# An eight-core transformer kernel: the head of layer 0 put in another order, two fills moved to GpSimd

## The chip, the cores and the metric

The kernel runs on all eight cores of one Trainium2 chip, one batch element per core, with no traffic between cores. The metric is device time in microseconds of the slowest core; a lower number is better. The kernel before has a median of 193.86 us. TensorE (PE) does matmuls, with weight loads shown apart as PEld; VectorE (DVE), ScalarE (ACT) and GpSimd (POOL) do elementwise work; SyncE (SP) issues nearly all DMAs. Each engine takes its instructions in the order in which the program gives them, and waits on semaphores.

## The reference

Each core computes, for one `x` of 1024 tokens by 128 features:

```python
x = x + layernorm(encoder(layernorm(x)))      # four encoder layers, D=128, 16 heads, hidden 512
x = x + layernorm(ffn(layernorm(x)))          # gated feed-forward, hidden 512

def encoder(x):
    x = sqrt(D) * x + sinusoidal_pos_emb      # added once
    for i in range(4):
        h = layernorm(x, ln1_s[i], ln1_b[i])
        q, k, v = h @ Wq + bq, h @ Wk + bk, h @ Wv + bv
        x = x + linear_attention(elu(q) + 1, elu(k) + 1, v) @ Wo + bo
        h = layernorm(x, ln2_s[i], ln2_b[i])
        x = x + relu(h @ W1 + b1) @ W2 + b2
    return layernorm(x, lnf_s, lnf_b)
```

All of it is float32. Linear attention sums `k^T v` over all tokens of the batch element, so no token's attention can end before the keys and values of the last token are there.

## The kernel before

**Tiles and segments.** The 1024 tokens are two tiles of 512, and four segments of 256 (segments 0 and 1 are the first tile, 2 and 3 the second). Activations are kept feature-major in `xc` (128 features by 1024 tokens). The input `xt` is token-major.

**Precision.** A float32 matmul is made of faster ones: a value is split into a high part (`hhi`, `whi`) and a low part (`hlo`, `wlo`), and the products high by high, high by low and low by high are summed in a PSUM bank. The "high products" of a segment are `pe_kv_hi` (L615, L616), the products with `hlo` are `pe_kv_lo` (L624); for the queries of a whole tile they are `pe_q_hi` (L640, L641) and `pe_q_lo` (L647).

**The head** is what happens until layer 0's attention. For each segment s:

- VectorE: statistics of the raw input (`dve_stats0` L222, `dve_aggregate0` L229). ScalarE: their reciprocal root (`act_rs0`, L418, L420). VectorE: the input norm (`dve_norm0`, L237) into `xn0`, which shares memory with `qp`.
- TensorE: transposes to feature-major (`pe_transpose0`, L565). VectorE: the position table `emb` is added (`dve_embed`, L244), which makes `xc`.
- ScalarE: square (`act_square`, L449). TensorE: a matmul with ones sums the squares over the features (`pe_var`, L601). ScalarE: Ln and Exp (`act_ln_var` L468, `act_rstd` L473) make the reciprocal root.
- VectorE: the product of `xc` and it is written twice, as high part `hhi` (`dve_hi`, L320) and as full value `hf` (`dve_full`, L330; for segment 3 in PSUM, L327). GpSimd subtracts (`lo`, L337) and makes `hlo`; for segment 3 VectorE does it.
- TensorE: keys and values, then queries. ScalarE and VectorE turn them into positive features (`act_key`, `act_value`, `act_q`, `dve_kp`, `dve_qp`), and TensorE sums keys times values over all segments (`pe_kvsum`, L657).

Beside that, layer 0's weights get the layernorm scale and bias folded in: ScalarE builds a diagonal matrix from the vectors `vec` (`act_folds0`, L428), TensorE multiplies (`pe_fold(0, 0)` for query, key and value, `pe_fold(0, 1)` for W1, L589), VectorE adds the biases `br` and writes `wall` (`dve_fold_add`, L297), ScalarE copies the high part to `whi` (`act_qkv_hi`, L434), GpSimd subtracts for `wlo` (`pool_qkv_lo`, L537). GpSimd's `plus` (L289) prepares the biases. The first queries of the second tile, `pe_q_hi(0, 1)`, wait for `dve_fold_add(0, 1)`, because they reuse its PSUM bank.

**Fills.** VectorE begins with four fills: both halves of `br` (896 columns), `hhi` and `hlo` (1024 columns). SyncE waits for a fill of `br` before it loads biases into that half; `load_bias(1)` stands ahead of the 2.8 MB load of `fw`.

**Fillers.** `pe_warm_up(n)` issues n matmuls of ones by ones into a bank that nobody reads (L559), each run as two passes. They keep TensorE working while it waits.

**What sets the order.** It is written out by hand: each engine has one block of calls, in which loops over l (the layers) have special cases for l == 0. Nothing reorders it. The places that the change touches are the start of the blocks of GpSimd, ScalarE, VectorE and TensorE, and one wait of SyncE.

Of the kernel before, what the change touches and what calls it, by code (L numbers as in the profile page):

```python
# [8 lines left out]
F32 = mybir.dt.float32  # L9
# [60 lines left out]
def encoder_ffn(nc, x, consts, embed, wpack, vecs, brow, fpack, out):  # L70
    with ExitStack() as ctx:
# [62 lines left out]
        emb_in = [sem(f"emb_in{t}") for t in range(TILES)]  # L134
        set_done, br_set, v_set, ones_set, f_const = sems("set_done br_set v_set ones_set f_const")
        bn0, ag0, ln0, rs0_done, xn0_done, t0_done = sems("bn0 ag0 ln0 rs0_done xn0_done t0_done")
# [911 lines left out]
        with nc.Block() as block:  # L1048
            @block.sync
            def _(sp):  # L1050
# [33 lines left out]
                load_weights(1)  # L1084
                sp.wait_ge(br_set, 2)
                load_bias(1)
# [10 lines left out]
            def _(pool):  # L1097
                pool.memset(ones[:, :], 1.0).then_inc(ones_set, 1)  # L1098
                pool_eye()
                pool.memset(v[:, :, D:D + 2], 1.0).then_inc(v_set, 1)  # L1100
                pool.memset(half_neg[:, :], -0.5)
# [3 lines left out]
                pool_qkv_lo(0)  # L1105
                folds(pool, 1)
                for l in range(L):
                    new = f_slots(l - 1) if l > 0 else ()
                    lo(pool, 2 * l, 0)
                    lo(pool, 2 * l, 1)  # L1110
                    lo(pool, 2 * l, 2)
                    pool_centre(l)
                    if l == 0:
                        pool_w1_lo(0)
                    pool_w2_lo(l)
                    pool_f_lo(new[2:])
                    pool_square(2 * l + 1, 2)
                    pool_square(2 * l + 1, 3)
                    lo(pool, 2 * l + 1, 0)
                    lo(pool, 2 * l + 1, 1)  # L1120
                    lo(pool, 2 * l + 1, 2)
                    lo(pool, 2 * l + 1, 3)
                    if l < L - 1:
                        pool_qkv_lo(l + 1)
                        pool_w1_lo(l + 1)
                        pool_f_lo(f_slots(l)[:2])
# [10 lines left out]
            def _(act):  # L1137
# [3 lines left out]
                act_rs0(0)  # L1141
                act_rs0(1)
                act_qkv_hi(0)
                act_square(0, 0)
                act_square(0, 1)
                act_ln_var(0, 0)
                for l in range(L):
                    act_rstd(2 * l, 0)
                    if l == 0:
                        act_rs0(2)  # L1150
                        act_rs0(3)
                    act_ln_var(2 * l, 1)
                    act_rstd(2 * l, 1)
                    if l == 0:
                        act_square(0, 2)
# [98 lines left out]
            def _(dve):  # L1254
                dve.memset(br[:, 0, :], 0.0).then_inc(br_set, 1)
                dve.memset(hhi[:, :].bitcast(F32), 1.0).then_inc(set_done, 1)
                dve.memset(hlo[:, :].bitcast(F32), 0.0).then_inc(set_done, 1)
                dve.memset(br[:, 1, :], 0.0).then_inc(br_set, 1)
                dve_stats0(0)
                dve_stats0(1)  # L1260
                dve_aggregate0(0)
                dve_aggregate0(1)
                dve_norm0(0)
                dve_norm0(1)
                dve_fold_add(0, 0)
                dve_embed(0)
                dve_embed(1)
                dve_stats0(2)
                dve_stats0(3)
                dve_aggregate0(2)  # L1270
                dve_aggregate0(3)
                dve_norm0(2)
                dve_norm0(3)
                for l in range(L):
                    new = f_slots(l - 1) if l >= 1 else ()
                    old = f_slots(l - 2) if l >= 2 else ()
                    if l > 0:
                        dve_add_ffn(l - 1, 2)
                        dve_row_sums(l)
                        dve_hi(2 * l, 0)  # L1280
                        dve_full(2 * l, 0)
                        dve_hi(2 * l, 1)
                        dve_add_ffn(l - 1, 3)
                        dve_full(2 * l, 1)
                        dve_low_max(old[2:3])
                    else:
                        dve_hi(0, 0)
                        dve_full(0, 0)
                        dve_embed(2)
                        dve_embed(3)  # L1290
                        dve_hi(0, 1)
                        dve_full(0, 1)
                    dve_hi(2 * l, 2)
# [97 lines left out]
            def _(pe):  # L1391
# [9 lines left out]
                pe_var(0, 1)  # L1401
                pe_warm_up(6, HEAD_WARM)
                pe_transpose0(2)
                pe_transpose0(3)
                for l in range(L):
                    if l == 0:
                        pe_kv_hi(0, 0)
                    pe_var(2 * l, 2)
                    if l > 0:
                        pe_kv_hi(l, 0)  # L1410
                    pe_kv_hi(l, 1)
                    pe_kv_lo(l, 0)
                    pe_var(2 * l, 3)
                    pe_kv_lo(l, 1)
                    if l == 0:
                        pe_q_hi(0, 0)
                        pe_q_lo(0, 0)
                        pe_fold(0, 1)
                    pe_kv_hi(l, 2)
# [107 lines left out]
```

## Time and profile before

| | value |
|---|---|
| median of 3 runs | 193.86 us (193.62 to 194.0) |
| the profiled execution | 195.4 us |
| its span, slowest core (core 4) | 193.7 us |
| spans of the eight cores | 190.4, 190.9, 190.2, 192.7, 193.7, 189.8, 193.1, 192.0 us |
| TensorE busy, core 4 | 176.4 us (91%) |
| VectorE / ScalarE / GpSimd busy | 144.5 (75%) / 127.0 (66%) / 71.9 us (37%) |
| mean granted clock, core 4 | 0.991 |

The span runs from the first to the last instruction of a core; the execution's own time has 1.7 us more around it. The profiled execution is 1.5 us above the median. TensorE is busy nearly throughout, but its busy time includes fillers and says little about which wait ends last in the head. That is read from single instructions in order of time.

### The profile page before, as it was taken

Reading aid. Unit: us, or ns where it says so; the run is one execution under the profiler, and the core shown is the slowest. Engines: PE = TensorE matmul, PEld = TensorE weight load, DVE = VectorE, ACT = ScalarE, POOL = GpSimd, SP = SyncE. Lnnn points to the kernel's source line nnn. Section 1 sums busy time; section 2 is a strip of 40 time slices with the busy share of each in tenths; the row PEclk is TensorE's granted clock in tenths of the full one; section 3 lists DMA queues with packets and bytes.
Section 4 is the critical chain, followed back from the end, with each engine's and each line's share of the span. In section 5 each row is a group of like instructions: output and inputs, shape, how many; then the busy total and the mean of one; then the engine's idle time right before and its main releaser. Section 6 shows DMA issues by size and latency. Waiting matters only on the chain.

```text
span 193.7 us, 3123 instructions; the slowest of 8 cores (189.8 to 193.7 us)
## 1 busy us (share of the span) xinstructions
PE 176.4 (91%) x980; PEld 145.7 (75%) x980; DVE 144.5 (75%) x370; ACT 127.0 (66%) x314; POOL 71.9 (37%) x96
## 2 busy tenths in 40 slices
PE   7799999999999999999999899998389789999970
PEld 7677878878878778878898669897257558888850
DVE  6575986997887989887989788979259565555264
ACT  2367576867777857777867776557072189998461
POOL 2354347375456376456386535000334120000020
PEclk9999999999999999999999999999879999999999
DMA  4999422000050000000000000000000000000012
GB/s 69 269 301 369 169 67 97 4 0 2 0 154 12 2 0 0 2 3 0 0 3 0 2 0 0 3 2 0 7 0 0 0 0 2 3 0 0 0 41 68
DMA packets 2905, 7.98 MB, mean 41 GB/s; under 512 B 452, under 2 KB 1220, under 8 KB 2760
## 3 DMA queue, kind: packets, MB, share of 16 engines
q1 hardware_dynamic: 2744, 7.75, 13.4%
q8 instruction: 9, 0.15, 0.3%
q10 hardware_dynamic: 144, 0.02, 0.1%
q14 instruction: 8, 0.07, 0.1%
HBM read 7.25 MB, written 0.52 MB: 40 GB/s over the span
## 4 chain that ended last, share of the span: by engine, by line
PE 62%; DVE 21%; ACT 7%; issue 4%; DMA 3%; POOL 0%; DVEq 0%; ACTq 0%
PE bank L878 8%; PE bank L601 8%; PE bank L881 8%; DVE alo L388 5%; PE bank L685 4%; PE bank L589 3%; PE bank L657 3%; PE bank L666 3%; DMA vec<-vecs 3%; PE bank L707 3%; PE bank L708 2%; PE bank L632 2%; PE bank L631 2%; PE bank L630 2%; PE bank L624 2%
## 5 line engine op out<-in xcount | busy, mean ns | idle before, releaser
L337 POOL TENSOR_TENSOR hlo<-hf,hhi 127x256 fp32r<-127x256 f32 x28 | 20.6, 740 | 14.9 <-DVE hf L330 14.0
L537 POOL TENSOR_TENSOR wlo<-wall,whi 128x512 fp32r<-128x512 f32 (+1 forms) x12 | 14.3, 1193 | 19.9 <-ACT whi L434 19.9
L601 PE MATMUL bank<-sq,ones 128*128 128x256 f32 x64 | 19.0, 399 | 1.0 <-ACT sq L449 0.8
L320 DVE TENSOR_TENSOR hhi<-xc,bank 127x256 fp32r<-127x256 f32 x32 | 13.4, 419 | 8.6 <-ACT bank L473 8.2
L468 ACT ACTIVATE bank<-bank 128x256 f32<-128x256 f32 x32 | 11.7, 365 | 12.2 <-PE bank L601 11.8
L388 DVE SCALAR_TENSOR_TENSOR alo<-bank,ahi 128x512 fp32r<-128x512 f32 x32 | 19.5, 679 | 0.0
L510 ACT ACTIVATE ahi<-bank 128x512 fp32r<-128x512 f32 x32 | 16.5, 604 | 3.6 <-PE bank L716 3.6
L878 PE MATMUL bank<-ahi,fhi 128*128 128x512 f32 x40 | 16.1, 403 | 2.5 <-POOL alo L929 0.9
L449 ACT ACTIVATE sq<-xc 128x256 f32<-128x256 f32 x27 | 10.9, 414 | 9.9 <-DVE xc L394 6.3
L707 PE MATMUL bank<-hhi,whi 128*128 128x256 f32 x64 | 17.2, 304 | 0.1
L630 PE MATMUL bank<-ahi,whi 128*128 128x256 f32 (+1 forms) x48 | 16.5, 343 | 0.5 <-DVE alo L388 0.5
L881 PE MATMUL bank<-alo,fhi 128*128 128x512 f32 x40 | 15.6, 390 | 0.0
L708 PE MATMUL bank<-hhi,wlo 128*128 128x256 f32 x64 | 15.6, 280 | 0.0
L631 PE MATMUL bank<-ahi,wlo 128*128 128x256 f32 (+1 forms) x48 | 15.3, 318 | 0.0
L632 PE MATMUL bank<-alo,whi 128*128 128x256 f32 (+1 forms) x48 | 15.3, 318 | 0.0
L553 POOL TENSOR_TENSOR flo<-fw,fhi 128x512 fp32r<-128x512 f32 x11 | 13.8, 1278 | 0.0
L967 ACT ACTIVATE g<-bank,vec 128x512 f32<-128x512 f32 x16 | 11.5, 717 | 3.3 <-PE bank L881 3.2
L601 PEld LDWEIGHTS bank<-sq,ones 128*128 128x128 f32 x64 | 10.2, 188 | 4.6 <-ACT sq L449 3.2
L707 PEld LDWEIGHTS bank<-hhi,whi 128*128 128x128 f32 x64 | 12.0, 188 | 1.5 <-DVE hf L330 0.8
L878 PE MATMUL bank<-ghi,fhi 128*128 128x512 f32 x32 | 12.6, 395 | 0.0
L881 PE MATMUL bank<-glo,fhi 128*128 128x512 f32 x32 | 12.6, 392 | 0.0
L559 PE MATMUL bank<-ones 128*128 128x128 f32 x72 | 11.5, 322 | 1.1 <-POOL ones L1098 1.1
(159 smaller groups left out, 496.2 us busy)
## 6 DMA issues: line engine op xcount, KB each, us to landing
fw<-fpack SPq DMA_DIRECT2D x1, 2816.0 KB, 17.5
wall<-wpack SPq DMA_DIRECT2D x3, 448.0 KB, 3.8
wall<-wpack SPq DMA_DIRECT2D x4, 320.0 KB, 6.4
xt<-x SPq DMA_DIRECT2D x2, 256.0 KB, 5.7
emb<-embed SPq DMA_DIRECT2D x2, 256.0 KB, 5.7
out<-ob SPq DMA_DIRECT2D x4, 128.0 KB, 1.8
wall<-wpack SPq DMA_DIRECT2D x1, 256.0 KB, 8.2
wall<-wpack SPq DMA_DIRECT2D x1, 192.0 KB, 5.8
```

The source lines that it names most:

```text
L337: engine.tensor_tensor(feats(hlo)[:, seg(s)], product, feats(hhi)[:, seg(s)], ALU.subtract).then_inc(lo_done[s], 1)
L388: dve.scalar_tensor_tensor(alo[:, m, tile(t)], bank(4 * t + m), 0.0, ahi[:, m, tile(t)], ALU.max, ALU.subtract).then_inc(rlo_done, 1)
L510: act.activation(ahi[:, m, tile(t)], bank(4 * t + m), ACT.Relu).then_inc(rhi_done, 1)
L537: pool.tensor_tensor(wlo[:, l % 2, cols], wall[:, l % 2, cols], whi[:, l % 2, cols], ALU.subtract).then_inc(done, 1)
L601: pe.matmul(rstd(j, s), ones[:, :], sq[:, seg(s)], start=True, stop=True).then_inc(var_done, 1)
L630: pe.matmul(out_ap, lhi, rhi, start=start, stop=False)
L631: pe.matmul(out_ap, llo, rhi, start=False, stop=False)
L632: return pe.matmul(out_ap, lhi, rlo, start=False, stop=stop)
L707: pe.matmul(o, whi[:, l % 2, w1_cols(m)], hhi[:, seg(s)], start=s % SPT == 0, stop=False)
L708: pe.matmul(o, wlo[:, l % 2, w1_cols(m)], hhi[:, seg(s)], start=False, stop=False)
L878: pe.matmul(out_ap, fhi[:, w], xh, start=start, stop=False)
L881: return pe.matmul(out_ap, fhi[:, w], xl, start=False, stop=stop)
```

## The change

It touches the head only. On **VectorE** the fills of `hlo` and of the second half of `br` are gone; segment 0 is aggregated ahead of segment 1's statistics; `dve_embed(0)` stands ahead of the fold sum; and the high and full products of segments 0 and 1 stand ahead of the second tile's input norm, whose embeds follow it directly. On **GpSimd** the two fills stand behind the identity matrix, and layer 1's `folds` behind the three subtractions of layer 0. On **ScalarE** `act_square(0, 0)` stands ahead of `act_qkv_hi(0)`, and the Ln and Exp of segment 1 ahead of `act_rs0(2)` and `act_rs0(3)`. On **TensorE** the six fillers ahead of the second tile's transposes become two, the high products of segments 0 and 1 stand ahead of those transposes, and `pe_kv_lo` of both and `pe_q_hi(0, 0)` ahead of `pe_var(0, 2)`. **SyncE** waits on a semaphore of its own for the second fill of `br`.

```diff
-                sp.wait_ge(br_set, 2)
+                sp.wait_ge(br1_set, 1)
                 load_bias(1)
...
                 pool_eye()
+                pool.memset(hlo[:, :].bitcast(F32), 0.0).then_inc(set_done, 1)
+                pool.memset(br[:, 1, :], 0.0).then_inc(br1_set, 1)
                 pool.memset(v[:, :, D:D + 2], 1.0).then_inc(v_set, 1)
...
                 pool_qkv_lo(0)
-                folds(pool, 1)
                 for l in range(L):
...
                     lo(pool, 2 * l, 2)
+                    if l == 0:
+                        folds(pool, 1)
...
+                act_square(0, 0)
                 act_qkv_hi(0)
-                act_square(0, 0)
                 act_square(0, 1)
                 act_ln_var(0, 0)
                 for l in range(L):
                     act_rstd(2 * l, 0)
+                    act_ln_var(2 * l, 1)
+                    act_rstd(2 * l, 1)
                     if l == 0:
                         act_rs0(2)
                         act_rs0(3)
-                    act_ln_var(2 * l, 1)
-                    act_rstd(2 * l, 1)
-                    if l == 0:
                         act_square(0, 2)
...
-                dve.memset(hlo[:, :].bitcast(F32), 0.0).then_inc(set_done, 1)
-                dve.memset(br[:, 1, :], 0.0).then_inc(br_set, 1)
                 dve_stats0(0)
+                dve_aggregate0(0)
                 dve_stats0(1)
-                dve_aggregate0(0)
                 dve_aggregate0(1)
...
-                pe_warm_up(6, HEAD_WARM)
-                pe_transpose0(2)
-                pe_transpose0(3)
+                pe_warm_up(2, HEAD_WARM)
```

The rows below are the instructions of an engine in program order; `bank1` to `bank7` are PSUM banks. VectorE from the fold sum on, before. `bank1` and `bank2` hold the reciprocal roots of segments 0 and 1, `bank6` and `bank5` the transposed segments 2 and 3:

```order
L297 TENSOR_TENSOR wall<-bank3,br 128x384
L244 TENSOR_TENSOR xc<-bank0,emb 128x256
L244 TENSOR_TENSOR xc<-bank4,emb 128x256
L222 BN_STATS st<-xt 128x6 x4
L229 BN_AGGR mv<-st 128x2 x4
L237 TENSOR_SCALAR qp<-xt,mv,rs 128x128 x4
L320 TENSOR_TENSOR hhi<-xc,bank1 127x256
L330 TENSOR_TENSOR hf<-xc,bank1 127x256
L244 TENSOR_TENSOR xc<-bank6,emb 128x256
L244 TENSOR_TENSOR xc<-bank5,emb 128x256
L320 TENSOR_TENSOR hhi<-xc,bank2 127x256
L330 TENSOR_TENSOR hf<-xc,bank2 127x256
```

The same place of VectorE now:

```order
L244 TENSOR_TENSOR xc<-bank0,emb 128x256
L297 TENSOR_TENSOR wall<-bank3,br 128x384
L244 TENSOR_TENSOR xc<-bank4,emb 128x256
L222 BN_STATS st<-xt 128x6 x4
L229 BN_AGGR mv<-st 128x2 x4
L320 TENSOR_TENSOR hhi<-xc,bank1 127x256
L330 TENSOR_TENSOR hf<-xc,bank1 127x256
L320 TENSOR_TENSOR hhi<-xc,bank2 127x256
L330 TENSOR_TENSOR hf<-xc,bank2 127x256
L237 TENSOR_SCALAR qp<-xt,mv,rs 128x128 x4
L244 TENSOR_TENSOR xc<-bank6,emb 128x256
L244 TENSOR_TENSOR xc<-bank5,emb 128x256
```

The four instructions of the norm moved from ahead of all four products to behind them, and the fold sum moved behind the first embed.

TensorE from the sums of squares of segments 0 and 1 to that of segment 2 (`bank4<-sq`), before. `bank3` and `bank0` take keys and values of segments 0 and 1:

```order
L559 MATMUL bank7<-ones 128x128 x6
L565 MATMUL bank6<-eye,qp 128x128 x2
L565 MATMUL bank5<-eye,qp 128x128 x2
L615 MATMUL bank3<-whi,hhi 128x256
L616 MATMUL bank3<-wlo,hhi 128x256
L615 MATMUL bank3<-whi,hhi 128x256
L616 MATMUL bank3<-wlo,hhi 128x256
L601 MATMUL bank4<-sq,ones 128x256
```

TensorE now, from the transposes of segments 2 and 3 on (eight high products stand ahead of them, behind two fillers):

```order
L565 MATMUL bank6<-eye,qp 128x128 x2
L565 MATMUL bank5<-eye,qp 128x128 x2
L624 MATMUL bank3<-whi,hlo 128x256 x2
L624 MATMUL bank0<-whi,hlo 128x256 x2
L640 MATMUL bank1<-hhi,whi 128x512
L641 MATMUL bank1<-hhi,wlo 128x512
L601 MATMUL bank4<-sq,ones 128x256
```

Between the transposes and segment 2's sum of squares stood four high products of segment 0; now four low products and the two high query products stand there.

## Rows read from the trace of the kernel before

**Rows 1.** Chain of waits, core 4: start us, us, what.
```profile
14.58 0.42 ACT sq L449
15.05 0.71 PE bank L601 x2
...
17.71 0.23 PE bank L641
...
20.27 0.47 PE bank L640
```

**Rows 2.** VectorE in order of time: start us, us, engine, line, operation, count, idle before.
```profile
8.06 1.11 DVE L237 TENSOR_SCALAR qp<-xt,mv,rs 128x128 f32<-128x128 f32 x4 [0.37 <-ACT rs L420]
9.09 0.55 DVE L297 TENSOR_TENSOR wall<-bank,br 128x384 f32<-128x384 f32 x1
9.56 0.74 DVE L244 TENSOR_TENSOR xc<-bank,emb 128x256 f32<-128x256 f32 x2
...
12.44 1.12 DVE L237 TENSOR_SCALAR qp<-xt,mv,rs 128x128 f32<-128x128 f32 x4 [1.08 <-ACT rs L420]
13.47 0.41 DVE L320 TENSOR_TENSOR hhi<-xc,bank 127x256 fp32r<-127x256 f32 x1
...
14.14 0.74 DVE L244 TENSOR_TENSOR xc<-bank,emb 128x256 f32<-128x256 f32 x2
...
19.44 0.68 DVE L297 TENSOR_TENSOR wall<-bank,br 128x512 f32<-128x512 f32 x1
```

**Rows 3.** ScalarE in order of time.
```profile
9.67 0.52 ACT L434 ACTIVATE whi<-wall 128x384 fp32r<-128x384 f32 x1 [1.32 <-DVE wall L297]
10.10 0.71 ACT L449 ACTIVATE sq<-xc 128x256 f32<-128x256 f32 x2
...
12.64 0.37 ACT L468 ACTIVATE bank<-bank 128x256 f32<-128x256 f32 x1
13.04 0.37 ACT L473 ACTIVATE bank<-bank 128x256 f32<-128x256 f32 x1
```

**Rows 4.** TensorE in order of time.
```profile
8.81 0.85 PE L565 MATMUL bank<-eye,qp 128*128 128x128 f32 x4
9.50 1.06 PE L559 MATMUL bank<-ones 128*128 128x128 f32 x8
...
13.94 0.38 PE L615 MATMUL bank<-whi,hhi 128*128 128x256 f32 x1
14.16 0.28 PE L616 MATMUL bank<-wlo,hhi 128*128 128x256 f32 x1
14.28 0.29 PE L615 MATMUL bank<-whi,hhi 128*128 128x256 f32 x1
```

**Rows 5.** Busy time by stretch (PE, PEld, DVE, ACT, POOL; clock, DMA).
```profile
20.00:25.00 5.00, 4.94 (x35) 4.34 (x35) 4.51 (x12) 2.98 (x9) 2.45 (x3) 1.00 0.36 132
```

**Rows 6.** GpSimd in order of time.
```profile
0.79 0.20 POOL L1098 MEMSET ones<- 128x128 f32 x1 [0.29 <-POOLq L1517]
...
7.40 0.93 POOL L289 TENSOR_SCALAR br<-br,eye 128x256 f32<-128x256 f32 x1
```

**Rows 7.** Core 0: VectorE's first statistics; loads of the position table by line.
```profile
4.86 0.81 DVE L222 BATCH_NORM_STATS2 st<-xt 128x6 f32<-128x128 f32 x4
```

**Rows 8.** Core 0: the loads of the position table, first and last start, time to landing.
```profile
L1073 SPq DMA_DIRECT2D emb<-embed x2: 351/392/432, 2.2 to 3.1; - x2
...
DMA to landing us min/median/max: 5.5/5.7/5.9
```

**Rows 9.** Core 4, TensorE behind its two longest idle stretches.
```profile
7.42 0.89 PE L589 MATMUL bank<-wall,fold 128*128 128x192 f32 x4 [1.39 <-ACT fold L429]
...
138.77 0.66 PE L878 MATMUL bank<-hhi,fhi 128*128 128x512 f32 x1 [3.57 <-issue]
...
142.51 0.39 PE L881 MATMUL bank<-hlo,fhi 128*128 128x512 f32 x1
142.75 0.39 PE L878 MATMUL bank<-hhi,fhi 128*128 128x512 f32 x1
```

More of the change, by code:

```diff
@@ L134, in encoder_ffn @@
         emb_in = [sem(f"emb_in{t}") for t in range(TILES)]
-        set_done, br_set, v_set, ones_set, f_const = sems("set_done br_set v_set ones_set f_const")
+        set_done, br_set, br1_set, v_set, ones_set, f_const = sems("set_done br_set br1_set v_set ones_set f_const")
         bn0, ag0, ln0, rs0_done, xn0_done, t0_done = sems("bn0 ag0 ln0 rs0_done xn0_done t0_done")
@@ L1264, in _ @@
                 dve_norm0(1)
+                dve_embed(0)
                 dve_fold_add(0, 0)
-                dve_embed(0)
                 dve_embed(1)
@@ L1271, in _ @@
                 dve_aggregate0(3)
+                dve_hi(0, 0)
+                dve_full(0, 0)
+                dve_hi(0, 1)
+                dve_full(0, 1)
                 dve_norm0(2)
                 dve_norm0(3)
+                dve_embed(2)
+                dve_embed(3)
                 for l in range(L):
@@ L1285, in _ @@
                         dve_low_max(old[2:3])
[L1286 to L1292, printed above, removed]
                     dve_hi(2 * l, 2)
@@ L1407, in _ @@
                         pe_kv_hi(0, 0)
-                    pe_var(2 * l, 2)
-                    if l > 0:
-                        pe_kv_hi(l, 0)
[L1411 to L1418, printed above, removed]
+                        pe_kv_hi(0, 1)
+                        pe_transpose0(2)
+                        pe_transpose0(3)
+                        pe_kv_lo(0, 0)
+                        pe_kv_lo(0, 1)
+                        pe_q_hi(0, 0)
+                        pe_var(0, 2)
+                        pe_q_lo(0, 0)
+                        pe_var(0, 3)
+                        pe_fold(0, 1)
+                    else:
+                        pe_var(2 * l, 2)
+                        pe_kv_hi(l, 0)
+                        pe_kv_hi(l, 1)
+                        pe_kv_lo(l, 0)
+                        pe_var(2 * l, 3)
+                        pe_kv_lo(l, 1)
                     pe_kv_hi(l, 2)
```

## The prediction

> **What bounds the kernel now.** I read the spans of the cores first, then the chain of waits, then the head of the program (the first 24 us) on each engine in order of time, on the slowest core, core 4. Times in the text are us from that core's start. A short name stands for a step and its segment: norm(2) is the input normalization of segment 2, var(2) the matmul that sums its squares, rstd(2) ScalarE's Ln and Exp on that sum, hi(2) and full(2) the two products on VectorE that make `hhi` and `hf`.
>
> The reader is to see two things in the chain of waits [rows 1]. First, var(2) at 15.05 lies on it, and it started because the square of segment 2 had just come (14.58 + 0.42 = 15.00). Second, from 15.05 on it is TensorE and the steps that feed segments 2 and 3, up to q_hi(1) (L640, second tile) at 20.27. That matmul waits for the sum L297 on VectorE, which ends at 19.44 + 0.68 = 20.12 [rows 2]. L297 stands in VectorE's queue behind hi(3), full(3) and the subtraction of segment 3, so q_hi(1) hangs on rstd(3), that on var(3), and that on ScalarE's queue, where the square of segment 3 stands behind Ln(2), which waits for var(2). This order isn't touched. So **whatever var(2) loses or gains, q_hi(1) loses or gains**, and behind 20.27 TensorE is all but full (4.94 busy of 5.00 in the stretch from 20 to 25 [rows 5]), so nothing there takes it up. The question is when var(2) starts in the new order.
>
> **The change part by part, on core 4.** Nothing moves before the first norm: VectorE waits for x, and ScalarE for the vectors, so norm(0) and norm(1) still run from 8.06 to 9.17 [rows 2].
>
> *VectorE, first tile.* embed(0) now goes ahead of the fold sum. The four transposes run from 8.81, 0.11 apart and 0.28 long at the least [rows 4], the first two done at about 9.20, so embed(0) runs 9.24 to 9.65 instead of from 9.56: 0.32 earlier. The fold sum follows at 9.57 to 10.12 (0.48 later than 9.09), embed(1) at 10.04 to 10.45 (0.15 later).
>
> *ScalarE, first tile.* square(0) is put ahead of the copy to `whi`: 9.69 to 10.10. On TensorE the eight passes of filler from 9.50, 0.11 apart, still stand ahead of var(0) and end at 10.40, so var(0) runs 10.40 to 11.10 (0.7 for a var with its latency, the row at 15.05). Ln starts at 11.14, Exp 0.40 later (12.64 and 13.04 in [rows 3]), rstd(0) is there at 11.91. The copy waits for the fold sum: 10.16 to 10.68. square(1) starts 0.43 after it (9.67 and 10.10 in [rows 3]): 10.59 to 11.00; var(1) 11.05 to 11.75; Ln(1) goes in behind Exp(0) at 11.82, and with 0.77 for the pair rstd(1) is there at 12.59. Before, it was there at 13.04 + 0.37 = 13.41, as two pairs of small activations stood ahead of it. **The first tile gains 0.82 at rstd(1).**
>
> *VectorE, second tile.* This is where it is paid. norm(2) and norm(3) went at 12.44, ahead of everything of the first tile but its embeds; now they stand behind hi(0), full(0), hi(1), full(1). hi(1) starts at 12.63, and a pair of products takes 0.67 (13.47 to 14.14 in [rows 2]), so the norms run 13.30 to 14.42, **0.86 late**. Of this, embed(2) gets back most: it stood behind hi(0) and full(0) until 14.14; now it follows the norms and its transposes, 14.38 to 14.79. Its square is ready at about 15.25 instead of 15.00 (0.04 to start and 0.42). The small activations for norm(2) (L418, L420) end at 12.93 by the same spacing and are hidden by hi(1) and full(1).
>
> *TensorE, second tile.* The transposes of segment 3 wait for the end of norm(3), 14.42. Before, 13.56 (end of the norms) to 13.94 (first product behind the transposes) was 0.38 [rows 2, 4]; so the first product behind them is now at 14.80. Between them and var(2) there now stand kv_lo(0) and kv_lo(1), four products of 256 columns, and the two of q_hi(0). The first behind transposes takes 0.22, the next ones 0.12 each (13.94, 14.16, 14.28 in [rows 4]), a 512-wide one 0.23 (17.71 in [rows 1]): 0.22 + 3 x 0.12 + 2 x 0.23 = 1.04. **var(2) starts at 15.84 instead of 15.05: 0.79 late**, 0.25 of it from the late embed(2) and 0.54 from the six products that now stand ahead. Their input, GpSimd's subtraction of segments 0 and 1, is there by 14.3, so they don't wait. The first tile's kv_hi products are earlier by more than 1 us, but nobody waits for them: kv_lo(0) still comes after the transposes, and ScalarE takes no key before Ln(3).
>
> *The rest of the order.* q_lo(0) ahead of var(3), and the fold matmuls behind it: var(3) waits for its square, which waits for Ln(2), so q_lo(0) is hidden. The four fillers taken out (eight passes of 0.11, as in the row at 9.50) would have stood in an idle stretch; they cost and give nothing unless the clock falls (below). GpSimd's folds of layer 1 go behind its subtractions of segments 0 to 2, into its wait for VectorE's row sums; they are read only by the fold matmuls behind the sums over keys, and I cost them at nothing.
>
> *The two fills.* They leave VectorE, where on core 4 they were hidden by the wait for x. On GpSimd they stand ahead of kbc and of the bias sum L289. No row has such a fill there: the 128-column one takes 0.20 [rows 6], which by columns gives 1.6 and 1.4 us at most for 1024 and 896 columns, done at 4.8, well before L289 runs at 7.40. From above, the slowest kind per column on that engine is L289 with 0.93 for 256: 3.7 and 3.3 us, done at 8.8, which would put L289 at about 10.3 and the fold sum 0.8 late. I take the first, same kind of work on the same engine. SyncE's wait for the second fill has the last bias load and the large `fw` load behind it; with the fill done at 4.8 the queue isn't held up.
>
> *Other cores.* On core 0 VectorE went from its fills straight into the statistics at 4.86 [rows 7], so there the fills hid nothing and up to 0.7 is freed. But that core's position table, issued at 2.2, landed 5.5 later at 7.7 [rows 8], and embed(0) can't start before; the freed time ends in a wait for it, and now the fold sum stands behind that wait, and square(1) behind the fold sum. The same working gives var(2) 0.6 to 1.0 late there, by the table's arrival. So the shift is about alike on all cores.
>
> **The sum.** +0.79 on core 4: its span 193.7 goes to 194.5, and that execution's 195.4 to 196.2. It stands 1.5 above the median because x and the vectors came late on its slowest core; the difference is worked out within one core and holds for the median: 193.86 + 0.79 = 194.65.
>
> **The clock.** TensorE has two levels, 1.2 and 2.4 GHz; passes of the same shape show which. Behind 3.57 of idle the products from 138.77 on came 0.42 apart, nine of them up to 142.51, and then 0.24 apart [rows 9]: half rate, 1.6 us lost. Behind 1.39 of idle (row 7.42) there was no such loss. In the new order I find idle of 0.5, 0.1, 0.4 and 0.1 between 11.9 and 14.5 and 0.7 before var(3), so I keep 2.4 GHz. The Trainium skill (TensorE: Matmul & The Clock Gate, Part 4: PE-mode transpose) says that a transpose isn't counted as TensorE being busy the way a matmul is. By that rule the stretch around the second tile's transposes, now with four fillers less, is emptier than its rows look, and the clock may fall; no row shows transposes alone. By the trace the sum is +0.79, by the page +2.4.
>
> **The rivals.**
> *A, the queue doesn't count:* six products ahead of var(2) cost nothing because the square comes later than I think or their start is hidden. Then only embed(2)'s 0.25 is left: 194.1, within the bound. For it: the 0.25 is the firmer half. Against it: TensorE runs in program order and the square is ready 0.6 before its turn.
> *B, faster:* the head is set by the start of the first tile, and the cores on which the fills stood ahead of the statistics are the slowest in most runs. They then start 0.7 earlier and give back 0.25: 193.86 - 0.45 = 193.4. It decides when rstd(1) comes 1.6 or more earlier than before instead of 0.82, since var(2) = rstd(1) + 3.25 now and rstd(1) + 1.64 before. Against it: the table landing at 7.7, and the cores with the latest x are the slowest ones.
> *C, the clock falls* to 1.2 GHz behind 12: +1.6 on top, 196.2. *D, slow fills on GpSimd:* +0.8 on top, 195.4.
>
> **How the numbers follow.** Differences under 0.2% (0.39 us) can't be told from no change here. Forecast (0.45 to 1.1 late) 0.69; A 0.13; B 0.09; C 0.05; D 0.04. Slower is the forecast with C and D, less a little that falls under the bound: 0.76. Same is A and that little: 0.15. Faster 0.09. The forecast's own range is 194.3 to 195.0; to hold 8 in 10 it is drawn to 193.9 below, into A, and to 195.3 above.
>
> **What would show it.** Right: in the changed trace norm(2) starts behind full(1), var(2) starts behind q_hi(0) with no idle, 1.0 us behind the last transpose, and q_hi(1) is 0.6 to 1.0 later counted from the first norm. Wrong: rstd(1) 1.6 earlier (B), or idle right before var(2) (A), passes of 256 columns 0.2 apart between 12 and 18 (C), the bias sum on GpSimd ending behind 9.5 (D), or a late q_hi(1) that is made good before layer 1.

## The result and the profile after

| | before | changed |
|---|---|---|
| median, runs taken in turn (22 each) | 194.35 us | 195.32 us |
| ratio | 1 | 1.0065, 95% interval 1.0046 to 1.0084 |
| profiled execution / its slowest span | 195.4 / 193.7 us | 195.91 / 194.2 us (core 7) |
| mean span of the eight cores | 191.25 us (24 runs) | 192.24 us (21 runs) |

By the ratio it is slower by 1.26 us (0.89 to 1.63), where 0.79 was forecast; the medians differ by 0.97. The mean over cores rose by 1.0. The before column of the last row is from a later set of runs; the standard errors of both means are 0.06 and 0.07. In some executions the cores of one die stand at a lower granted clock than the others and the time is longer; ratios and means leave these out, and three runs (e10 to e12), in which one die stood at 0.81 for part of nearly every execution, have no ratio.

The two profiled executions can't be compared by their clocks: on core 7 x and the vectors came earlier than on core 4 before. So I count everything from the **first embed** of a core, and compare those distances. They agree within 0.1 on the eight cores of a profile, where the absolute times differ by 2 us.

VectorE of the changed kernel, core 7, in order of time (start us, us, engine, line, operation, count, idle before), for [rows 2]:

```profile
9.11 0.42 DVE L244 TENSOR_TENSOR xc<-bank,emb 128x256 f32<-128x256 f32 x1 [1.17 <-PE bank L565]
9.45 0.55 DVE L297 TENSOR_TENSOR wall<-bank,br 128x384 f32<-128x384 f32 x1
...
12.45 0.42 DVE L320 TENSOR_TENSOR hhi<-xc,bank 127x256 fp32r<-127x256 f32 x1
12.79 0.41 DVE L330 TENSOR_TENSOR hf<-xc,bank 127x256 f32<-127x256 f32 x1
13.12 1.55 DVE L237 TENSOR_SCALAR qp<-xt,mv,rs 128x128 f32<-128x128 f32 x4
14.76 0.94 DVE L244 TENSOR_TENSOR xc<-bank,emb 128x256 f32<-128x256 f32 x2
...
20.21 0.68 DVE L297 TENSOR_TENSOR wall<-bank,br 128x512 f32<-128x512 f32 x1
```

The order is the one written, and the norms of the second tile start where they were to, 4.01 behind the first embed (forecast 13.30 - 9.24 = 4.06). But **they take 1.55 instead of 1.12**. All four are of one shape; the view of that line in this stretch shows that a single one is long:

```profile
L237 DVE TENSOR_SCALAR qp<-xt,mv,rs x4: 337/339/778, 13.1 to 14.3; 128x128 f32<-128x128 f32 x4
```

Three take 0.34 and one 0.78 (nanoseconds, min/median/max). GpSimd in the same stretch:

```profile
12.54 1.53 POOL L337 TENSOR_TENSOR hlo<-hf,hhi 127x256 fp32r<-127x256 f32 x2 [0.91 <-DVE hf L330]
```

It runs its subtractions of segments 0 and 1 from 12.54 to 14.07. Before the change GpSimd did no subtraction while the norms ran: on core 4 its first came at 14.37, and the longest of the four norms took 0.35. (GpSimd's last work on layer 1's folds, one-input instructions of 127 columns and less, ran beside the first two norms there, until 12.83, and left them at 0.35 and 0.34.) The second norm starts at 13.38, and 13.38 + 0.78 = 14.16 is just behind the end of the second subtraction. The Trainium skill (SBUF — State Buffer, Who interferes with whom) says that a VectorE instruction which uses both of its port pairs, as a scalar operation on SBUF data may, and one of GpSimd lock each other out for a whole instruction instead of sharing. The long norm, which ends 0.09 behind the second subtraction, agrees. The norm before it doesn't: it starts at 13.12, inside the first subtraction (12.54 to 13.27), and takes 0.34. So an overlap alone doesn't make a norm long, and this trace doesn't show what decides which one is. The experiments below test whether the subtraction is the cause.

TensorE, for [rows 4]:

```profile
14.21 0.95 PE L565 MATMUL bank<-eye,qp 128*128 128x128 f32 x4 [0.55 <-DVE qp L237]
14.92 0.71 PE L624 MATMUL bank<-whi,hlo 128*128 128x256 f32 x4
15.47 0.39 PE L640 MATMUL bank<-hhi,whi 128*128 128x512 f32 x1
15.69 0.39 PE L641 MATMUL bank<-hhi,wlo 128*128 128x512 f32 x1
15.93 0.59 PE L601 MATMUL bank<-sq,ones 128*128 128x256 f32 x2
16.17 0.58 PE L647 MATMUL bank<-hlo,whi 128*128 128x512 f32 x1
17.30 0.70 PE L601 MATMUL bank<-sq,ones 128*128 128x256 f32 x2 [0.55 <-ACT sq L449]
...
21.03 0.47 PE L640 MATMUL bank<-hhi,whi 128*128 128x512 f32 x1 [0.82 <-DVE wall L297]
```

var(2) at 15.93 follows q_hi(0) with no idle, 1.01 behind the first product after the transposes (14.92), as forecast (1.04). q_hi(1) at 21.03 waits for L297, as before. The chain of waits of the changed kernel (start, us, what), for [rows 1]:

```profile
13.20 1.48 DVE qp L237 x4
...
14.72 0.44 PE bank L565 x2
15.16 0.47 PE bank L624 x4
15.63 0.23 PE bank L640
15.86 0.23 PE bank L641
16.09 0.45 PE bank L601 x2
```

Before, var(2) hung on its square; now the chain goes through the norms and the queue of products. Where q_hi(1) starts, counted from the first embed:

| | norms start | norms take | embed(2) | var(2) | q_hi(1) |
|---|---|---|---|---|---|
| before (8 cores) | 2.81 to 2.89 | 1.12 | 4.50 to 4.58 | 5.42 to 5.50 | 10.64 to 10.72 |
| forecast | 4.06 | 1.12 | 5.14 | 6.60 | 11.82 |
| changed (8 cores) | 4.01 | 1.55 | 5.64 | 6.81 to 6.84 | 11.92 to 11.95 |

Behind q_hi(1) nothing changes: the first product that needs the finished sum over keys (L679) starts 5.54 to 5.55 later on all cores of both kernels, and the transposes of the output stage 112.99 to 113.13 later. So q_hi(1) is 1.24 later (mean to mean), and that is passed on whole. From there to the end a core takes 57.9 to 60.4 us in either kernel, differently from core to core.

The rest of the head of the changed profile holds no loss. GpSimd's two fills:

```profile
1.75 0.95 POOL L1100 MEMSET hlo<- 128x1024 f32 x1
2.63 0.84 POOL L1101 MEMSET br<- 128x896 f32 x1
...
6.89 0.97 POOL L289 TENSOR_SCALAR br<-br,eye 128x256 f32<-128x256 f32 x1 [0.95 <-DMA br<-brow]
```

They end at 3.47, and the bias sum L289 waits for its load, not for them. TensorE kept full speed on core 7: the 512-wide products of q_hi(0) are 0.22 apart, as in [rows 1].

### The profile page after: what moved, and what is told of

Same layout as the page of the kernel before. It is cut to its first block, busy times and chain, and to the rows that moved or that the text cites. A ratio compares the mean times of both kernels' runs of the same rounds, so it can differ in the third digit from the quotient of the medians.

```text
span 194.2 us, 3107 instructions; the slowest of 8 cores (190.5 to 194.2 us)
## 1 busy us (share of the span) xinstructions
PE 176.1 (91%) x972; PEld 144.8 (75%) x972; DVE 144.5 (74%) x368; ACT 127.2 (66%) x314; POOL 73.4 (38%) x98
## 4 chain that ended last, share of the span: by engine, by line
PE 60%; DVE 23%; ACT 7%; issue 4%; DMA 3%; POOL 0%; DVEq 0%; SPq 0%; ACTq 0%
PE bank L878 8%; PE bank L601 8%; PE bank L881 8%; DVE alo L388 5%; PE bank L685 4%; PE bank L657 3%; PE bank L666 3%; DMA wall<-wpack 3%; PE bank L589 3%; PE bank L707 3%; PE bank L708 2%; PE bank L632 2%; PE bank L630 2%; PE bank L631 2%; PE bank L624 2%
## 5 line engine op out<-in xcount | busy, mean ns | idle before, releaser
L320 DVE TENSOR_TENSOR hhi<-xc,bank 127x256 fp32r<-127x256 f32 x32 | 13.4, 419 | 9.1 <-ACT bank L473 8.7
L468 ACT ACTIVATE bank<-bank 128x256 f32<-128x256 f32 x32 | 11.7, 365 | 12.0 <-PE bank L601 11.5
L473 ACT ACTIVATE bank<-bank 128x256 f32<-128x256 f32 x32 | 11.9, 373 | 0.7
```

## Experiments: the queue and the stretched norms

Distances below are counted from the first embed, on the cores of one profile. "Ratio" is against the kernel before, run in turn on the same chip.

**e2: var(2) ahead of the six products.**

```diff
                         pe_transpose0(3)
+                        pe_var(0, 2)
                         pe_kv_lo(0, 0)
                         pe_kv_lo(0, 1)
                         pe_q_hi(0, 0)
-                        pe_var(0, 2)
```

> The changed kernel with one move: var(2) stands right behind the second tile's transposes, ahead of kv_lo(0), kv_lo(1) and q_hi(0). The figure that is read is the time from the first embed to q_hi(1): 10.64 to 10.72 us before, 11.92 to 11.94 changed, on every core looked at. My prediction's theory (the six products cost 0.54): 11.4, and 0.5 us off the changed kernel's time. Rival (the lateness is nearly all in the norms and embeds, the queue costs 0.25 at var(2) and only 0.13 at its Ln): 11.8, and 0.1 us off.

Measured: ratio 1.0062 (1.0015 to 1.0109). var(2) came at 6.57, 0.25 earlier than in the changed kernel, and q_hi(1) at 11.90 to 11.92 on five cores: 0.02 earlier, where 11.4 was expected and 11.8 by the rival. (Core 3 waited for its second load of x.) The products were not gone, they now stand ahead of var(3), and that is as late as before: core 7, TensorE,

```profile
15.20 0.70 PE L601 MATMUL bank<-sq,ones 128*128 128x256 f32 x2 [0.52 <-ACT sq L449]
15.55 0.82 PE L624 MATMUL bank<-whi,hlo 128*128 128x256 f32 x4
...
16.67 0.39 PE L647 MATMUL bank<-hlo,whi 128*128 128x512 f32 x1
16.90 0.59 PE L601 MATMUL bank<-sq,ones 128*128 128x256 f32 x2
```

var(3) has no idle before it, where the changed kernel had 0.55. On cores 0 and 6 something else happened: core 6, busy time by stretch (PE, PEld, DVE, ACT, POOL; granted clock, DMA share, GB/s),

```profile
14.00:15.00 1.00, 0.48 (x3) 0.24 (x3) 0.84 (x2) 0.42 (x1) 0.00 (x0) 1.00 1.15 356
15.00:17.00 2.00, 2.00 (x8) 1.79 (x9) 0.13 (x1) 0.96 (x3) 0.00 (x0) 0.57 0.96 327
17.00:18.60 1.60, 1.60 (x5) 1.25 (x4) 0.63 (x2) 0.00 (x0) 0.83 (x2) 0.50 0.91 310
```

and its products, 0.43 apart instead of 0.23:

```profile
13.45 0.95 PE L565 MATMUL bank<-eye,qp 128*128 128x128 f32 x4 [0.54 <-DVE qp L237]
14.92 0.92 PE L601 MATMUL bank<-sq,ones 128*128 128x256 f32 x2 [0.52 <-ACT sq L449]
...
16.49 0.63 PE L640 MATMUL bank<-hhi,whi 128*128 128x512 f32 x1
16.92 0.63 PE L641 MATMUL bank<-hhi,wlo 128*128 128x512 f32 x1
```

Behind 0.54 and 0.52 of idle, with four transposes between, the granted clock fell to half, 1.2 GHz, and q_hi(1) came at 13.50, 1.6 later. That is rival C, in this variant. (The Trainium skill, TensorE: Matmul & The Clock Gate, Part 4, has transposes not counting as busy like other matmuls; by that the stretch is emptier than it looks. The trace agrees that the fall comes here on two cores, but does not show transposes alone; in the changed kernel the same four transposes, behind 0.55 of idle, brought no fall on any core.)

**e9: as e2, with two fillers between the transposes and var(2).**

> As e2, with two fillers between the second tile's transposes and var(2), where TensorE stood idle for 0.5 us. Theory (in e2 the clock fell to half rate on cores 0 and 6 because TensorE had too little to do around the second tile's transposes): no core at half rate in the head, all at 11.9 from first embed to q_hi(1). Rival (the fall has nothing to do with how busy TensorE is there): again one to three cores of eight at 13.5.

Measured: ratio 1.0101 (1.0072 to 1.0131); q_hi(1) at 11.90 to 11.92 on seven cores, 12.20 on one whose second load of x was late, and no core at half rate in that stretch. So the fall costs what e2 showed and fillers may prevent it (one profile each), but neither var(2)'s place nor the clock brings the loss back.

**e3: as e2, and GpSimd's subtraction of segment 1 waits for the norms.**

```diff
                     lo(pool, 2 * l, 0)
+                    if l == 0:
+                        pool.wait_ge(xn0_done, SEGS)
                     lo(pool, 2 * l, 1)
```

> As e2, and GpSimd's subtraction of segment 1 waits until VectorE has done the second tile's norms. In the changed kernel the four norm instructions take 1.55 us while that subtraction runs, before they took 1.12 with no subtraction beside them. Theory that GpSimd's two-input subtraction holds VectorE's norm back: the four take 1.12 again, embed(2) and Ln(2) come 0.43 earlier, first embed to q_hi(1) 11.4. Rival (the norms are slow for another reason, such as their place behind full(1)): 1.55 stays and 11.8 stays.

Measured: the norms take 1.11, embed(2) comes at 5.21, var(2) at 6.13, and **q_hi(1) at 11.46 to 11.49, 0.46 earlier**. Core 7:

```profile
14.11 1.11 DVE L237 TENSOR_SCALAR qp<-xt,mv,rs 128x128 f32<-128x128 f32 x4
```

The ratio did not follow: 1.008 (1.0041 to 1.012, four runs). The mean span rose by 0.73 over the kernel before, against 0.96 in e2, with standard errors of 0.15 and 0.24. In the profile one core was at half rate earlier in the head (last section).

**e15: the hold alone, in the changed order of TensorE** (with the two fills back on VectorE, which made no difference in e13 below).

> The changed kernel with the fills back on VectorE and GpSimd's subtraction of segment 1 held until the second tile's norms are done; the six products stay ahead of var(2). If GpSimd's subtraction is what stretches the norms from 1.12 to 1.55, they are 1.11 here although the order of TensorE is that of the changed kernel, and embed(2) starts 5.21 behind the first embed instead of 5.64. kv_lo(1) then waits for the held subtraction (5.14 to 5.87 on GpSimd), so var(2) can't start before 6.5 and q_hi(1) comes 0.25 to 0.45 earlier than in the changed kernel, 11.5 to 11.7; mean span 0.2 to 0.45 below that kernel without fills. Rival: the norms are slow because of the products' own reads by TensorE or ScalarE; then they stay 1.55 and nothing moves but kv_lo(1).

Measured: norms 1.11 to 1.12, embed(2) 5.21, as expected, so the rival (slowed by other readers) falls. But var(2) came at 6.77 to 6.80 and q_hi(1) at 11.88 to 11.91, 0.04 earlier than in the changed kernel, not the 0.25 to 0.45 expected. kv_lo(1) now waits for the held subtraction (GpSimd 14.52 to 15.25), and the rest of the queue stands behind it:

```profile
14.69 1.12 PE L624 MATMUL bank<-whi,hlo 128*128 128x256 f32 x4
...
16.11 0.59 PE L601 MATMUL bank<-sq,ones 128*128 128x256 f32 x2
```

The ratio was 1.0145 (1.012 to 1.017, six runs), far more than a q_hi(1) at 11.90 explains; see "left open". The four kernels together:

| q_hi(1) | subtraction beside the norms | subtraction held |
|---|---|---|
| six products ahead of var(2) | 11.92 to 11.95 | 11.88 to 11.91 |
| var(2) ahead of them | 11.90 to 11.92 | 11.46 to 11.49 |

Either cure alone gives next to nothing, both give 0.46: the two costs lie over each other. For the upper right cell that is in part the hold's own doing, since it makes kv_lo(1) late; 0.04 is what the hold brings there, not what the stretch costs.

**e12: the kernel before with one more subtraction on GpSimd, beside the norms.** This is the test from the other side. To make room, GpSimd's folds of layer 1 go behind its subtractions (not shown in the cut).

```diff
                 pool_qkv_lo(0)
-                folds(pool, 1)
+                pool.wait_ge(set_done, 2)
+                pool.wait_ge(rs0_done, 3)
+                pool.tensor_tensor(hf[:, seg(3)], hhi[:, seg(3)].bitcast(F32), hlo[:, seg(3)].bitcast(F32), ALU.subtract)
...
```

> The kernel before with one two-input subtraction of 256 columns more on GpSimd (on fills, into a part of hf that nobody reads then), released when VectorE's second-tile norms may start; layer 1's folds go behind the subtractions to make room. The output is the reference's. Theory (such a subtraction holds back the norms on VectorE): the four norms take 1.5 to 1.6 instead of 1.12, and q_hi(1) comes 0.4 later, 11.1 instead of 10.7. Rival (the slow norms of the changed kernel are due to their place): 1.12 and 10.7.

There is no ratio; the distances are from cores 0 to 3, and in the head the others agree with them. The norms take **1.52 to 1.53**, and q_hi(1) comes at 11.05 to 11.13, 0.41 late. Core 3, that line and GpSimd:

```profile
L237 DVE TENSOR_SCALAR qp<-xt,mv,rs x4: 336/341/747, 10.7 to 11.9; 128x128 f32<-128x128 f32 x4
```

```profile
10.82 0.82 POOL L1108 TENSOR_TENSOR hf<-hhi,hlo 128x256 f32<-128x256 f32 x1 [1.27 <-ACT rs L420]
```

Again one long norm of four. That GpSimd's subtraction stretches the norms is shown in both directions. What it costs in time isn't shown here: the mean span of cores 0 to 3 was 191.48 against 191.29 before, with standard errors of 0.19 and 0.13.

## Experiments: the front and the fills

**e7: the kernel before with only the front of the change** (aggregate of segment 0, embed(0) and square(0) early).

```diff
+                act_square(0, 0)
                 act_qkv_hi(0)
-                act_square(0, 0)
...
                 dve_stats0(0)
+                dve_aggregate0(0)
                 dve_stats0(1)
-                dve_aggregate0(0)
...
+                dve_embed(0)
                 dve_fold_add(0, 0)
-                dve_embed(0)
```

> The kernel before with only the changes ahead of the second tile: segment 0 aggregated first, embed(0) ahead of the fold sum, square(0) ahead of the copy to whi. The fills stay on VectorE. My prediction's theory: the first embed 0.3 us earlier against the first fold matmul, and that is kept. Rival: on the cores whose fold matmuls wait for the weights, TensorE's queue (fold, three fillers, transposes) holds the first embed at 1.9 us behind the first fold matmul in either order, nothing is won, and segment 1 loses some tenths since the fold sum and the copy now stand ahead of its embed and square: mean span 0 to 0.2 us over before.

Measured: ratio 0.998 (0.9963 to 0.9998), mean span 190.97 against 191.25: the front gains 0.28 (+- 0.08) on the mean. q_hi(1) stays at 10.69 to 10.75 behind the first embed on six cores (on core 3 the second load of x was late, on core 6 the second tile's norms came 0.15 later), so the gain is in the first embed itself. That is counted from the first fold matmul (L589), which on these cores starts when the weights and the diagonal made of the vectors are there. On core 4 before, where x was late too, it was 9.56 - 7.42 = 2.14, and the fold sum stood right ahead of embed(0). On core 3 before it was 8.98 - 7.09 = 1.89 and embed(0) waited for the transposes, with the fold sum long done:

```profile
8.02 0.56 DVE L297 TENSOR_TENSOR wall<-bank,br 128x384 f32<-128x384 f32 x1 [0.20 <-PE bank L589]
8.98 0.76 DVE L244 TENSOR_TENSOR xc<-bank,emb 128x256 f32<-128x256 f32 x2 [0.40 <-PE bank L565]
```

The changed kernel's core 7 has the same 1.89 (7.22 to 9.11), set by TensorE's queue:

```profile
7.22 0.89 PE L589 MATMUL bank<-wall,fold 128*128 128x192 f32 x4 [1.11 <-DMA wall<-wpack]
7.95 0.83 PE L559 MATMUL bank<-ones 128*128 128x128 f32 x6
8.62 0.60 PE L565 MATMUL bank<-eye,qp 128*128 128x128 f32 x4
```

So where the weights are late and x is not, putting embed(0) first gains nothing. But the slowest core didn't go without: over e7's twelve runs its span was 192.12 on the mean, against 192.46 before, 0.34 less. Between the two cores just compared, q_hi(1) behind the first fold matmul went from 12.52 to 13.81: +1.29.

**e4 and e14: the kernel before with only the two fills on GpSimd.**

> The kernel before with the two fills alone moved to GpSimd, and SyncE's own semaphore. Theory: first embed to q_hi(1) stays 10.7, the fills take 0.95 and 0.85 on GpSimd, and the time stays within 0.2 us of before, since the position table or TensorE's queue (start fillers, fold, three fillers) still hold the first embed. Rival (the fills had set the head on the cores where the statistics followed them directly): 0.3 to 0.7 us faster.

> The kernel before with nothing but the two fills on GpSimd, as an earlier run, in more rounds. Theory F: mean span as before, slowest core 0.3 to 0.7 further above it, ratio 1.002 to 1.004. Theory N: mean and slowest as before, ratio 0.999 to 1.001. First embed to q_hi(1) 10.64 to 10.72 in both, but for cores on which the second load of x is late.

Measured: 1.0011 (0.9974 to 1.0049) and 0.9999 (0.9975 to 1.0022); q_hi(1) 10.64 to 10.72 but for two cores in each profile that waited for their second load of x. The mean span was 0.06 and 0.34 below before, with standard errors of 0.25 and 0.13, so a small gain on the mean isn't excluded by e14; in the time none shows.

**e13: the changed kernel with the fills back on VectorE.**

> The changed kernel with its two fills put back on VectorE, everything else kept. So far the four kernels with the fills on GpSimd and the new order showed the slowest core 1.5 to 2.4 us above the mean of the eight, the kernel before and those with the fills on VectorE 1.05 to 1.2. Theory F, the fills on GpSimd spread the cores: here the slowest core comes back to about 1.2 above the mean, mean span 1.0 above before as in the changed kernel, ratio about 1.005. Theory N, chance or the order itself: mean +1.0 to +1.2, slowest 1.5 to 1.9 above it, ratio 1.0065 to 1.009. Within each core nothing moves in either: first embed to q_hi(1) 11.92 to 11.95, norms of the second tile 1.55 long.

Measured: 1.0064 (1.0028 to 1.01), mean span 192.16, +0.88; the slowest core 1.5 above the mean, as in the changed kernel, where theory F had 1.2. In e14 it was 1.33 above the mean, where F had 1.5 to 1.9 (before: 1.2). Both speak against theory F, that the fills spread the cores, though the standard errors are 0.24 and 0.13. No cost or gain of the fills shows in the time.

**e8: the changed kernel again**, beside e7 and e9.

> The changed kernel once more, to have it and before on one chip with these. First embed to q_hi(1) 11.93 us on each core, mean span of the cores 1.0 us over before, the slowest core 1.0 to 1.5 over. If the clock of TensorE falls in the head of this order too, as it did on cores 0 and 6 of e2 (1.6 us on those), some core shows 13.5.

Measured: 1.0089 (1.0058 to 1.0121), which is 1.7 us and above the 1.0 to 1.5 expected; mean +1.22, distances as in the first profile.

## Experiments: the second tile first

If the late norm is the loss, an early one should be a gain. **e5** moves ScalarE's small activations of segments 2 and 3 ahead of the first tile's Ln, and takes four fillers out; **e6** puts embed(2) and embed(3) ahead of hi(0) and full(0) as well; **e16** is e6 with the front of e7 and with var(2) ahead of kv_hi(0). The cut shows e6's edit against before, without the fillers.

```diff
                 act_square(0, 1)
+                act_rs0(2)
+                act_rs0(3)
                 act_ln_var(0, 0)
...
                 dve_norm0(3)
+                dve_embed(2)
...
                         dve_hi(0, 0)
-                        dve_full(0, 0)
-                        dve_embed(2)
                         dve_embed(3)
+                        dve_full(0, 0)
```

> The opposite way: the kernel before with the second tile brought forward. ScalarE's small activations for norm(2) and norm(3) stand ahead of Ln(0) and Exp(0), where VectorE had been idle for 1.1 us waiting for them, and the six fillers ahead of the second tile's transposes are two. Nothing else moves. Theory (q_hi(1) hangs on the second tile, and the first tile has slack): norm(2) starts 0.7 earlier, first embed to q_hi(1) 10.0 instead of 10.7, and 0.7 us (0.36%) faster than before. Rival (first tile and TensorE's own work set q_hi(1), Exp(0) coming 0.65 later costs it): 10.7 or more, no gain.

> As e5, with embed(2) ahead of hi(0) and embed(3) ahead of full(0) on VectorE: the second tile goes ahead of the first one's products altogether. Theory (q_hi(1) follows the second tile one for one as long as TensorE has the time): embed(2) 0.6 us earlier than in e5 counted from the first embed, q_hi(1) at 9.5 to 9.6 instead of 10.1, mean span of the cores 0.5 us under e5's 190.8. Rival (the first tile's products, now 0.35 later, or TensorE's own work of some 5.3 us between kv_hi(0) and q_hi(1) take over): q_hi(1) stays at 10.0 to 10.1.

> The second tile's norm and first embed early, the front of the change, and var(2) ahead of the high products: the kernel whose earlier run fell to one disturbed die. From that run's undisturbed cores: first embed to q_hi(1) 10.19 (before 10.64 to 10.72), mean span 0.66 below before; ratio 0.9955 to 0.9975. Rival, the front and the early norm are worth the same wait and don't add (first embed earlier by up to 0.3, but the rest counted from it later by as much): ratio as the early norm and embed alone gave, 0.9964, or a little above it.

| | norms start | embed(2) | var(2) | q_hi(1) | ratio |
|---|---|---|---|---|---|
| before | 2.81 to 2.89 | 4.50 to 4.58 | 5.42 to 5.50 | 10.64 to 10.72 | 1 |
| e5 | 2.18 to 2.23 | 3.94 to 3.98 | 4.86 to 4.90 | 10.07 to 10.12 | 0.9979 (0.9945 to 1.0012) |
| e6 | 2.18 to 2.19 | 3.41 to 3.49 | 4.80 to 4.88 | 9.91 to 9.99 | **0.9964** (0.9947 to 0.9981) |
| e16 | 2.65 to 2.66 | 3.85 to 3.86 | 4.78 to 4.79 | 10.18 to 10.19 | **0.9966** (0.9946 to 0.9986) |

(Distances are of the cores whose x was in time: six of eight, six and seven.) e6 and e16 beat both kernels, by 0.7 us against before; e5's interval holds 1. Two earlier runs without a ratio, e10 (the kernel of e16) and e11 (the same with the two fills on GpSimd), had q_hi(1) at 10.18 to 10.20 on every core, and mean spans of cores 0 to 3 of 190.63 and 191.01 against 191.29 before: in the faster head, too, the fills on GpSimd gain nothing. These kernels confirm the reading of [rows 1] the other way round: what reaches q_hi(1) is the second tile's chain, norm, transposes, embed, square, var. In e6 embed(2) is 1.1 early but var(2) only 0.6, since kv_hi(0) stands ahead of it; so q_hi(1) missed the 9.5 to 9.6 expected. In e16 the norm is 0.5 later again than in e6, counted from the embed, which the front brought forward. Its ratio fits the rival, that the parts don't add, but lies within the range of the theory too, so the two aren't told apart.

## Why the forecast was right in sign and short in size

- **What bounds the head** was right. q_hi(1) hangs on the second tile and waits for L297, and all behind it moves along: 5.54 and 113.0 in both kernels.
- **First tile.** hi(0) and hi(1) start 2.53 and 3.34 behind the first embed; the forecast had 12.63 - 9.24 = 3.39 for the latter. Right.
- **Counted from the first norm**, the sign that the prediction named, it failed: q_hi(1) came 13.88 to 14.62 behind it instead of 12.21 to 12.91, 1.85 later on the mean and not 0.6 to 1.0. The prediction had the first norm stay where it was. With two fills fewer ahead of it, it starts at 5.07 to 5.73 on six cores instead of 6.32 to 6.70, and the first embed then waits 0.8 to 1.6 for TensorE's transposes or the position table. That the freed time would end in a wait was foreseen; therefore the distances here start at the first embed.
- **Norms late.** Start right (4.01 for 4.06). **The step that failed is "the norms run 13.30 to 14.42"**: 1.12 from [rows 2] was taken over into a stretch in which GpSimd subtracts. They take 1.55; e3, e15 and e12 show the cause. The 0.43 is most of why embed(2) came at 5.64 instead of 5.14, and it made var(2) come at 6.83 instead of 6.60.
- **The queue, 0.54.** Its length was right (1.01 for 1.04), its share was not. Since the stretched norms delay the square too, var(2)'s own wait for the queue is only 0.25 (e2), and even that is not a cost at q_hi(1), as the same products then hold var(3).
- "Whatever var(2) loses or gains, q_hi(1) loses or gains" held for the changed kernel (+1.35 at var(2), +1.24 at q_hi(1); the 0.1 is gone by Ln(2), as var(2) takes 0.59 behind the products and 0.70 where it waits for its square) and not for e2, where a queue moved from one var to the other.
- **The sum.** Behind the first embed the forecast had 11.82 - 10.71 = +1.11, measured +1.24. **This is the mis-sized term of the sum**, by 0.13, and the stretched norms are what it left out. From it the forecast took 0.32 for the earlier first embed, worked out on core 4; e7 gives 0.28 for that on the mean. 1.24 - 0.28 = 0.96, and the mean rose by 1.0 (e13 0.88, e8 1.22). On the mean the sum closes.
- **The slowest core** rose by 1.26 by the ratio, but the interval, 0.89 to 1.63, holds the 0.96. A core whose weights are late and whose x is in time gets nothing of the 0.32, and such a core was the slowest in the changed profile, which would give 1.24 to 1.29; against that, e7's slowest core did gain. So it was risky to take the slack of one core in one execution for that of all, but that it cost the forecast anything isn't shown.
- **The starting point.** The forecast of 194.65 stood on 193.86, the median of three executions. Over 22 it was 194.35. Of the 0.67 by which 195.32 lies above the forecast, and 0.02 above its range, 0.49 is this.
- **Fills:** hidden, as said. They took 0.95 and 0.84, not 1.6 and 1.4; D (slow fills) was out by far. The idle of 0.7 expected before var(3) was 0.55. **A** falls (no idle before var(2)), **B** too (q_hi(1) later on every core). **C** did not happen in the changed kernel's stretch but did in e2's.

**Left open.** Kernels with nearly the same q_hi(1) gave ratios from 1.0062 to 1.0145 (e2, e8, e9, e13, e15), their mean spans only +0.9 to +1.2; e3, with q_hi(1) 0.46 earlier, gave 1.008. The rest lies between the slowest core and the mean: 1.2 us in the kernel before, 1.5 to 2.5 in these, 1.3 and 1.5 with the fills alone (e14, e4), 1.05 to 1.2 in e5, e6, e7 and e16. e13 and e14 speak against the fills as the cause, and the profiles, one execution each, don't settle it: the late clock of the last section fell on the slowest core in e3, e8 and e9, but in e7 as well, and not in e13, e15 or the changed kernel. So of the 1.26 the 1.0 on the mean is shown to be the head; the last 0.26 is within the interval, and if it is real its cause is open.

## What to carry to other kernels

Take a duration from a row only together with what the other engines did in that row; when an edit moves it beside GpSimd work on SBUF, price that meeting. Two costs that lie over each other look free one at a time: cure both in one run before calling either of them harmless. With eight cores, read a slack on several of them before counting on it: it was there on core 4 and not on core 3. And take the starting time from as many executions as the result will be; three were 0.49 off.

## What the runs showed of the hardware

- A GpSimd subtraction of two SBUF inputs, 0.73 to 0.82 long, lengthened one 128x128 norm on VectorE from 0.34 to 0.75 or 0.78, and left the others alone, also the one that started inside the subtraction before it; the products (L320, L330), which read one operand from PSUM, took 0.41 or 0.42 beside or without it.
- It is not the subtraction alone: on core 7 the bias sum L289 (6.89 to 7.86, rows above) ran beside the norms of the first tile, the last of which took 0.54, and all four 1.39. GpSimd's multiplication for the folds (L282, 0.61, 127 columns) beside the second tile's norms in e5 lengthened one of them to 0.42 at most.

```profile
6.55 1.39 DVE L237 TENSOR_SCALAR qp<-xt,mv,rs 128x128 f32<-128x128 f32 x4
```

- TensorE starts at 1.2 GHz in every kernel (passes of filler 0.21 apart, later 0.11), and goes to 2.4 during or behind the fillers of the start; when, differs from core to core. On 131 of the 136 cores profiled it was there by 7.3, often before the first product with the weights and at most 1.4 behind it, but on one core each in the profiles of e3, e5, e7, e9 and e11 it came only at 10.4 to 10.7. e3, core 7:

```profile
6.65 1.62 PE L589 MATMUL bank<-wall,fold 128*128 128x192 f32 x4 [0.54 <-ACT fold L429]
8.06 1.49 PE L559 MATMUL bank<-ones 128*128 128x128 f32 x6
9.34 1.06 PE L565 MATMUL bank<-eye,qp 128*128 128x128 f32 x4
```

The same instructions take 0.89, 0.83 and 0.60 on core 7 of the changed kernel. The first embed came 3.44 behind the first product instead of 1.89. On core 6 of e8 the clock had risen and fell again behind 1.96 of idle (columns as above):

```profile
6.00:7.20 1.20, 0.13 (x1) 0.16 (x2) 0.98 (x6) 0.77 (x4) 0.76 (x2) 1.00 1.01 346
7.20:9.00 1.80, 1.80 (x8) 1.80 (x9) 1.48 (x7) 0.81 (x6) 0.78 (x1) 0.53 1.09 273
9.00:10.70 1.70, 1.70 (x10) 1.70 (x10) 0.40 (x2) 0.00 (x0) 0.00 (x0) 0.50 0.98 219
```

Each of these six cores had late weights or vectors (its first product at 6.65 to 7.11); in e3, e7, e8 and e9 it was the slowest of the profile or level with it. That is 1.3 to 1.6 us by which one execution can differ from another, seen in the order of before (e5, e7) as well as in the new one. Core 4 before and core 7 of the changed kernel had 1.39 and 1.11 of idle at that place and kept 2.4 GHz.
